# Row normalisation of the query, key and value projection: on ScalarE as scale and bias, with three input tiles

**Trace summary.** How to read it: one execution, slowest core, us unless ns; L and a number is a source line. 1 busy time by engine, 2 the same in 40 slices (tenths; PEclk the granted TensorE clock), 3 DMA queues, 4 the chain that set the end, 5 groups by cost and what they waited for, 6 DMA issues and landing times. The chain is left out here.

```text
span 2478.3 us, 47227 instructions
## 1 busy us (share of the span) xinstructions
PE 2203.6 (89%) x15156; PEld 1303.2 (53%) x15156; DVE 1930.9 (78%) x5492; ACT 1570.7 (63%) x3207; POOL 911.8 (37%) x1158
## 2 busy tenths in 40 slices
PE   6999997977489899999999999999987999999473
PEld 4666665865255434444444444444456566666363
DVE  4777776489498789989889889989836577777496
ACT  2555553266244459999999999999951455554264
POOL 1587786036354400000000000000011377787266
PEclk8999998999699979999999999999998999999797
DMA  4233353866277425554444445544236023232773
GB/s 121 77 128 112 103 196 107 276 198 187 85 207 204 143 60 93 99 97 90 94 88 90 89 94 98 95 97 89 53 104 211 18 86 103 94 108 68 227 230 103
DMA packets 233752, 298.78 MB, mean 121 GB/s; under 512 B 43150, under 2 KB 181457, under 8 KB 232867
## 3 DMA queue, kind: packets, MB, share of 16 engines
q1 hardware_dynamic: 206483, 235.82, 37.5%
q0 software_dynamic: 17152, 50.49, 5.4%
q10 hardware_dynamic: 9872, 9.45, 1.2%
HBM read 203.36 MB, written 100.60 MB: 123 GB/s over the span
## 5 line engine op out<-in xcount | busy, mean ns | idle before, releaser
L2297 DVE CUSTOM_DVE_ANT_0 banks<-banks,ahead_bias 128x128 f32<-128x128 f32 (+7 forms) x1024 | 760.7, 777 | 93.3 <-PE banks L2006 80.1
L2212 ACT ACTIVATE attn_probT<-banks 128x512 f32<-128x512 f32 x1152 | 623.1, 608 | 71.6 <-PE banks L2023 61.1
L2006 PE MATMUL banks<-ahead_kst,ahead_qst 96*128 96x512 bf16 (+3 forms) x1536 | 425.9, 337 | 12.0 <-DVE attn_low L2297 7.2
L2023 PE MATMUL banks<-ahead_qst,ahead_kst 99*128 99x256 bf16 (+3 forms) x2176 | 394.7, 280 | 6.7 <-ACT banks L2203 1.3
L2354 POOL CAST attn_lowp<-attn_lowT 128x32 bf16<-128x32 f32 x64 | 13.4, 209 | 847.4 <-DVE attn_lowT L2305 847.4
L2045 PE MATMUL banks<-attn_probT,ahead_vb 128*32 128x256 f32 (+3 forms) x4352 | 315.5, 400 | 8.6 <-ACT attn_probT L2212 8.0
L2203 ACT COPY banks<-ahead_biasT 128x512 f32<-128x512 f32 x480 | 281.2, 611 | 16.8 <-PE banks L2061 7.1
L2006 PEld LDWEIGHTS banks<-ahead_kst,ahead_qst 96*128 96x128 bf16 x1536 | 118.9, 97 | 264.8 <-DVE attn_low L2297 175.1
L2023 PEld LDWEIGHTS banks<-ahead_qst,ahead_kst 99*128 99x128 bf16 x2176 | 180.5, 97 | 140.1 <-ACT attn_probT L2212 43.2
L441 PE MATMUL banks<-ffn_xT,winT 128*128 128x512 f32 x512 | 247.9, 607 | 4.6 <-DVE ffn_w L758 1.7
L983 POOL TENSOR_TENSOR ffn_w1T<-ffn_ring,own 128x512 f32<-128x512 f32 x128 | 134.4, 1063 | 160.8 <-PE banks L478 91.6
(11 more groups left out here) (262 smaller groups left out, 3910.5 us busy)
## 6 DMA issues: line engine op xcount, KB each, us to landing
ffn_ring<-disp SPq DMA_DIRECT2D x144, 257.0 KB, 3.2
ahead_qst<-qparts SPq DMA_DIRECT2D x384, 64.0 KB, 2.9
ahead_kst<-kparts SPq DMA_DIRECT2D x192, 128.0 KB, 5.2
ffn_ring<-in_L_attn_x_dram SPq DMA_DIRECT2D x32, 512.0 KB, 4.7
ffn_w<-in_L_ffn_w_dram SPq DMA_DIRECT2D x16, 1024.0 KB, 9.3
ahead_bias<-neard SPq DMA_DIRECT2D x128, 128.0 KB, 2.1
ahead_biasT<-neardT SPq DMA_DIRECT2D x128, 128.0 KB, 5.7
ffn_ring<-x SPq DMA_DIRECT2D x32, 512.0 KB, 4.7
```

The costliest lines, as they stand in the source:

```text
L2006: mm = nc.tensor.matmul(score[k % 2][:, a:e], qst[0:K6, u, half, hh, ii * P:(ii + 1) * P], kst[0:K6, u, hh, a:e], start=True, stop=True)
L2023: mm = nc.tensor.matmul(tbank[t % 3][:, at:at + nb * P], kst[:, u, hh, j * P:(j + 1) * P], qst[:, u, half, hh, x:x + nb * P], start=(k == ...
L2212: nc.scalar.activation(probT[:, g % 2, i, 0:w], tbank[t % 3][:, 0:w], ACT.Exp, scale=-1.0).then_inc(s_exp, 1)
L2297: nc.vector.tensor_tensor_reduce(out=part, in0=part, in1=bias[:, hh, T - w:T], scale=1.0, scalar=BIG, op0=ALU.add, op1=ALU.min, accum_out= ...
```

**Old kernel.**

| | before |
|---|---|
| time, median of 3 runs | 2480.76 us (2478.89 to 2487.64) |
| span of the profiled execution | 2478.3 us |
| PE busy in the span | 2203.6 us (89%) |
| DVE busy | 1930.9 us (78%) |
| ACT busy | 1570.7 us (63%) |
| POOL busy | 911.8 us (37%) |
| window 758 to 783 us, inside the projection: PE, DVE, ACT, POOL busy | 22.71, 22.16, 10.52, 11.07 of 25.00 us |

**Task.**

```python
# x is (8, 1024, 256) float32: 8192 rows of 256
x = x + 0.5 * ffn(layernorm(x))        # attention over 16, MoE: stage 1
x = x + attn(layernorm(x))             # stage 2, this study
x = x + 0.5 * ffn(layernorm(x))        # stage 3

def layernorm(x, eps=1e-05):
    return (x - mean(x)) / sqrt(var(x) + eps)

def attn(x):                           # 16 heads of 16
    q, k, v = split(x @ W_attn.T + b_attn, 3)
    att = softmax(causal(q @ k.T / 4 + rel_bias))
    return (att @ v) @ W_proj.T + b_proj
```

**Modification.** The normalising moves from VectorE (`(x - mean) * rstd`) to ScalarE (`x * rstd + (-mean * rstd)`), at the end of the body of group n, for group n+2. VectorE also negates the mean, GpSimd multiplies it by the reciprocal deviation; both results get two buffers. The input gets a third buffer, lent from the first 256 columns of the bias rows of the attention stage, so those columns are zeroed after the last transposes.

```diff
-        xin = ph.sb("xin", [P, 2, GT, C])
+        xown = ph.sb("xin", [P, 2, GT, C])
+        xin = [xown[:, 0, :, :], xown[:, 1, :, :], pre.bias[:, 0:GT, 0:C]]
...
@@ sync
-                if exist(n)[1]:
-                    load(n + 2, u)
+                if n + XIN < NG:
+                    load(n + XIN)      # waits s_tps of group n
...
@@ scalar
+            def x_norm(n):
+                act.wait_ge(s_xmb, n + 1)
+                for t in range(GT):
+                    ins = nc.scalar.activation(xin[n % XIN][:, t, :], xin[n % XIN][:, t, :], ACT.Identity,
+                                               bias=xmb[:, n % 2, t:t + 1], scale=xrs[:, n % 2, t:t + 1])
+                ins.then_inc(s_xn, 1)
+
+            x_norm(0)
             xT_out(0, 0)
+            x_norm(1)
 
             def body(n, u):
                 high(n, 0)
...
                 middle(n, 3)
+                if exist(n)[1]:
+                    x_norm(n + 2)
...
@@ vector
             def x_stats(n, u):
...
                 wait_apart(dve, s_xst, n + 1)
+                if n:
+                    dve.wait_ge(s_xmb, n)
...
+                nc.vector.tensor_scalar(xneg[:, :], xmv[:, :, 0], -1.0, None, ALU.mult)
                 nc.vector.tensor_scalar(xve[:, :], xmv[:, :, 1], EPS, None, ALU.add).then_inc(s_xve, 1)
-
-            def x_norm(n, u):
-                dve.wait_ge(s_xrs, n + 1)
-                for t in range(GT):
-                    ins = nc.vector.tensor_scalar(xin[:, u, t, :], xin[:, u, t, :], xmv[:, t, 0:1], xrs[:, t:t + 1],
-                                                  ALU.subtract, ALU.mult)
-                ins.then_inc(s_xn, 1)
...
             x_stats(0, 0)
-            x_norm(0, 0)
+            x_stats(1, 1)
             xT_out(0, 0)
-            x_stats(1, 1)
 
             def body(n, u):
                 nxt, nxt2 = exist(n)
-                if nxt:
-                    x_norm(n + 1, 1 - u)
                 value(n, 0)
...
@@ gpsimd
             def x_rstd(n):
                 pool.wait_ge(s_xve, n + 1)
-                nc.gpsimd.tensor_tensor(xrs[:, :], xve[:, :], core.mhalf[:, :], ALU.pow).then_inc(s_xrs, 1)
+                if n >= 2:
+                    pool.wait_ge(s_xn, n - 1)
+                nc.gpsimd.tensor_tensor(xrs[:, n % 2, :], xve[:, :], core.mhalf[:, :], ALU.pow).then_inc(s_xrs, 1)
+                pool.wait_ge(s_xrs, n + 1)
+                nc.gpsimd.tensor_tensor(xmb[:, n % 2, :], xneg[:, :], xrs[:, n % 2, :], ALU.mult).then_inc(s_xmb, 1)
...
                 if n < HG:
-                    nc.gpsimd.memset(pre.bias[:, n, 0:T - 2 * P], 0.0).then_inc(pre.s_bz, 1)
+                    nc.gpsimd.memset(pre.bias[:, n, C:T - 2 * P], 0.0).then_inc(pre.s_bz, 1)
+                if n == NG - 1:
+                    pool.wait_ge(s_tps, 2 * NG)
+                    nc.gpsimd.memset(pre.bias[:, :, 0:C], 0.0).then_inc(pre.s_bz, 1)
```

More of the change, by code:

```diff
@@ L1612, in attention_qkv @@
     rows = x.rearrange("(g t p) c -> g p t c", p=P, t=GT)
+    XIN = 3
     with Phase(core, "qkv") as ph:
-        xin = ph.sb("xin", [P, 2, GT, C])
+        xown = ph.sb("xin", [P, 2, GT, C])
+        xin = [xown[:, 0, :, :], xown[:, 1, :, :], pre.bias[:, 0:GT, 0:C]]
         xT = ph.sb("xT", [P, 2, KB, GW])
@@ L1618, in attention_qkv @@
         part = ph.sb("part", [P, 4, 3, GW], BF16)
-        xst, xmv, xve, xrs = ph.sb("xst", [P, GT, 6]), ph.sb("xmv", [P, GT, 2]), ph.sb("xve", [P, GT]), ph.sb("xrs", [P, GT])
-        s_load = [ph.sem("load0"), ph.sem("load1")]
+        xst, xmv, xve, xrs = ph.sb("xst", [P, GT, 6]), ph.sb("xmv", [P, GT, 2]), ph.sb("xve", [P, GT]), ph.sb("xrs", [P, 2, GT])
+        xmb, xneg = ph.sb("xmb", [P, 2, GT]), ph.sb("xneg", [P, GT])
+        s_load = [ph.sem(f"load{v}") for v in range(XIN)]
+        s_xmb = ph.sem("xmb")
         s_store = [ph.sem(f"store{j}") for j in range(4)]
@@ L1637, in _, with load @@
         def _(sp):
[L1638 to L1645, removed]
+            def load(n):
+                if n >= XIN:
+                    sp.wait_ge(s_tps, 2 * (n - XIN + 1))
+                sp.dma_start(xin[n % XIN], rows[n, :, :, :]).then_inc(s_load[n % XIN], 16)
+            for n in range(XIN):
+                load(n)
             sp.wait_ge(s_neg, 1)
@@ L1685, in transposes @@
                     for t in range(GT):
-                        mm = nc.tensor.transpose(bank[k][:, t * P:(t + 1) * P], xin[:, u, t, k * P:(k + 1) * P],
+                        mm = nc.tensor.transpose(bank[k][:, t * P:(t + 1) * P], xin[n % XIN][:, t, k * P:(k + 1) * P],
                                                  core.ident[:, :])
@@ L1748, in x_stats @@
             def x_stats(n, u):
-                dve.wait_ge(s_load[u], (n - u) * 8 + 16)
+                dve.wait_ge(s_load[n % XIN], 16 * (n // XIN + 1))
                 for t in range(GT):
-                    ins = nc.vector.bn_stats(xst[:, t, :], xin[:, u, t, :])
+                    ins = nc.vector.bn_stats(xst[:, t, :], xin[n % XIN][:, t, :])
                 ins.then_inc(s_xst, 1)
                 wait_apart(dve, s_xst, n + 1)
+                if n:
+                    dve.wait_ge(s_xmb, n)
                 for t in range(GT):
@@ L2318, in _ @@
             nc.vector.memset(low[:, :, :], 0.0).then_inc(s_lz, 1)
-            dve.wait_ge(s_bz, HG)
+            dve.wait_ge(s_bz, HG + 1)
             dve.wait_ge(s_lz, 1)
```

**Forecast.** In the projection, TensorE and VectorE nearly full, one serial loop was taken to set a group's pace. +1.10 us less 0.17 gave 0.93 us in 14 groups, 13 us, plus 1 at the start: 2495 us, range 2484 to 2504.

**Effect.** Change in run time: +0.56%.

The changed kernel takes 2497.51 us (2495.85 to 2499.05, 5 runs) against 2480.76 us (2478.58 to 2487.64, 5 runs) before: ratio 1.0056, 95% interval 1.0041 to 1.0071. It is slower by about 14 us by the ratio. The profiled execution has a span of 2495.8 us against 2478.3 us.

The account below looks back on a forecast made before the run.

Parts of the forecast that it names:

- The place: Projection: normalising two groups ahead changes little for TensorE, as statistics of group n+2 stay late in body n; no size given.
- ScalarE's price, 0.70 us: Projection loop: four normalising instructions take 2.08 us on ScalarE against 1.38 on VectorE, +0.70 us per group.
- Negation and GpSimd's multiply, 0.40 us: Projection loop, ahead of the normalising: GpSimd's multiply with its wait adds 0.30 us, VectorE's negation 0.10 us per group.
- What comes back, 0.17 us: Projection: the old normalising, slowed in some groups, averaged 1.55 instead of 1.38 us, which gives 0.17 us back.
- The sum: Projection: 0.93 us in each of 14 groups is 13 us, plus 1 us at the start: 14 us slower.
- 1 us at the start: Start of the projection: 1 us more, added to the 13 us of the 14 groups.
- The other side, 2466 us: Projection: relieved VectorE lets normalising end before TensorE wants it, giving 2466 us; chance of faster by over 0.5%: 0.05.
- TensorE's steady wait of 15.2 us: Projection: TensorE's wait for the loop, without that ahead of the first transpose; 15.2 us, the most the change can win.
- The lent tile: End of the projection: the memset of the lent tile hides behind the last stores, so it adds no time.

**Why the prediction was right, and which of its sizes were off.**

The main cause: in the projection a group's period is one serial loop through VectorE's statistics, GpSimd's power, the normalising, TensorE's transposes and products, and VectorE's copies and subtractions back to the next statistics. The change took 1.3 us of work a group from VectorE, but replaced VectorE's step of 1.38 us in the loop by ScalarE's of 2.07 us and put a negation and a GpSimd multiply ahead of it: 12.25 us became 13.28 us in groups that no memset disturbs, and the kernel went from 2480.76 to 2497.51 us. With only the statistics and GpSimd's two steps behind them moved one group earlier, and ScalarE still normalising, the period was 11.20 us and the kernel took 2466.3 us, ratio 0.9921 to the kernel before against 1.0056 for the change.

1. *The place.* The change normalises two groups ahead; the prediction gave TensorE no lead from this, since the statistics stayed late in the body. That held: in the changed kernel ScalarE stands idle 3.35 us before it can normalise, and the transposes start 0.06 us after its end.
2. *ScalarE's price, 0.70 us.* The same form elsewhere in the kernel showed 2.08 us for four. Here it was 2.07 us against VectorE's 1.38, and with the four instructions alone put back on VectorE the period fell by 0.69 us. The Trainium skill, page "ScalarE: Activation LUTs", section "Rules for kernel authors", budgets about 0.3 us for an activation whose bias is given by a pointer, and 0.83 ns an element. That would make 0.51 us for 256 elements and 2.05 us for four, an estimate from that page, and the trace's 2.07 us agrees.
3. *Negation and GpSimd's multiply, 0.40 us.* With VectorE normalising, the third input tile and these two added, the period was 12.59 us against 12.25: 0.34 us. Slightly over-estimated.
4. *What comes back, 0.17 us.* The prediction took off what had slowed VectorE's normalising in some groups. It was 0.24 us: over the 13 periods between the transposes of groups 2 and 15 the mean went from 12.49 to 13.28 us, +0.79, not the full 1.03. In six groups before, a memset (a zeroing) on GpSimd ran beside the normalising and slowed it; on ScalarE it doesn't. One wait of 0.41 us for a load is gone as well, which the prediction didn't count.
5. *The sum.* Predicted were 14 groups of 0.93 us and 1 us at the start, 14 us. The traces have 13 periods of 0.79 us, 10.3 us, and 2.1 us up to the transposes of group 2: 12.4 us. Both terms were mis-sized: the repeated one was 2.7 us too large, as the mean lengthening was 0.79 us and there are 13 periods behind the start, and the start was 1.1 us too small. At the start the first normalising ended 1.6 us later (0.7 by ScalarE, 0.3 by the multiply and negation, 0.5 because the first load landed later; why it did is not shown), and the transposes of group 2 already had the longer wait, 1.86 us instead of 1.21. The two errors cancel in part. That the forecast of 2495 us lies only 2.5 us from the median of 2497.5 us is in part luck: of the 17.5 us between the two profiled spans, 5.1 us lie in later stages that the prediction has no term for.
6. *The other side, 2466 us.* It was said that the time could fall to 2466 us if the normalising ended before TensorE wanted it, and that TensorE's steady wait of 15.2 us was the most to be won. The change doesn't do that. The kernel that does, with statistics a group earlier, took 2466.3 us, but beside 2484.5 us for the kernel before in the same session: it won 18.1 us, more than the wait. The agreement of the two times is luck, and the wait was no upper bound.
7. *The lent tile.* Its memset was said to hide behind the last stores. From the last transposes to the attention stage it is 24.09 us with and without it, and the kernel before with the third tile alone took 2483.7 us beside 2484.5 us, ratio 0.9989 (0.9974 to 1.0003).

**What to carry to other kernels.**

Before moving work off a nearly full engine, follow the wait of the bounding engine backwards until it meets itself one round earlier. Here work on that loop cost its latency on whichever engine it ran, and the faster engine mattered more than the freer one; taking 1.3 us a group off the busy engine gained nothing while the loop stood. "Ahead" is set by the first step of the chain: moving the normalising ahead gained nothing while the statistics that feed it stayed, and moving only the statistics and the power behind them by one group turned 0.6% slower into 0.8% faster. Once the loop was cut, the freer engine was the right one: ScalarE cost 0.69 us a group on the loop and gained 0.50 us (11.70 to 11.20) off it.

**What the runs showed of the hardware that was not expected.**

A GpSimd memset slows the normalising on VectorE but not on ScalarE. With a memset of the same size beside it, in the timeline of the kernel before, and then of the changed kernel:

```profile
723.06 0.95 POOL L1837 MEMSET ahead_vb<- 128x1024 f32 x1
723.15 1.97 DVE L1763 TENSOR_SCALAR qkv_xin<-qkv_xin,qkv_xmv,qkv_xrs 128x256 f32<-128x256 f32 x4 [0.53 <-POOL qkv_xrs L1822]
```

```profile
727.46 0.95 POOL L1851 MEMSET ahead_vb<- 128x1024 f32 x1
...
727.56 2.07 ACT L1737 ACTIVATE qkv_xin<-qkv_xin,qkv_xmb,qkv_xrs 128x256 f32<-128x256 f32 x4 [3.35 <-POOL qkv_xmb L1833]
```

VectorE's four instructions took 1.97 us instead of 1.38, and the longest single one in that stage 1.01 us where the median is 0.41: the four began 0.09 us into the memset, and a first one held until just behind its end would take that long. The length of the memset sets the delay: beside memsets of 0.53, 0.74 and 0.95 us the four took 1.55, 1.76 and 1.97 us, and ended 1.10 to 1.11 us behind the memset each time (the first in the kernel before with the third input tile alone, the others in the kernel before). ScalarE's stayed at 2.07 us. The Trainium skill, page "SBUF — State Buffer", section "SBUF: two separate sides", says that VectorE, in a mode that uses two ports, and GpSimd take turns at one shared port pair, which whoever starts first holds for the whole instruction, while ScalarE never waits for it. If the normalising runs in such a mode, which no run here shows by itself, the trace agrees.

Longer instructions also appear where the faster schedule brings GpSimd's subtractions and VectorE's together: with the statistics earlier, one of GpSimd's took 1.62 us (1.16 us before) and a pair of VectorE's 2.24 us (1.92 us before). Which holds up which is not shown. Neither was on the path there.

Closing a wait of TensorE gains a little more than the wait. A group with one wait has 11.41 us busy, whether it waits 0.83 or 1.87 us, and one without has 11.20 us, all at a granted clock of 1.00. Its eight transposes take 1.04 us instead of 1.09. The other 0.16 us lies in the product ahead of them: its row is 3.60 us long, but where TensorE doesn't stop the transposes start 3.44 us after it did (750.53 to 753.97). The ends of matmuls in the profile are modelled, so how much of the 0.16 us is real is not shown. The starts show the sum of it: where a wait marked as 0.83 us went, the period fell by 1.05 us, from 12.25 to 11.20.
